# Attention loop of a post-norm transformer layer: value and key projections one head group later, and VectorE's side work set over the four head groups in another order

### What does this kernel compute?

```python
def _L0_attn_ref(x, Wq, Wk, Wv, Wo):          # x: 8 x 256 x 256, 16 heads, 4 key/value groups
    ...
    q = (x @ Wq.T).reshape(B, S, G, rep, D)
    k = (x @ Wk.T).reshape(B, S, G, D)
    v = (x @ Wv.T).reshape(B, S, G, D)
    ...
    scores = jnp.einsum('bqgrd,bkgd->bgrqk', q, k) * scale + bias
    attn = jax.nn.softmax(scores, axis=-1)
    o = jnp.einsum('bgrqk,bkgd->bqgrd', attn, v).reshape(B, S, Hd)
    return o @ Wo.T
...
x = _layernorm(x + _L0_attn_ref(x, L0_attn_Wq, L0_attn_Wk, L0_attn_Wv, L0_attn_Wo), axis=-1)
x = _layernorm(x + _L0_ffn_ref(x, ...), axis=-1)   # router: best 4 of 8 groups, 6 of 32 experts; shared expert
return x
```

### Which lines change?

`project_kv` goes from unit 2 of head group 0 to unit 1 of head group 1 (for item 0, one group later each), and the copies and splits that read its result go with it. On VectorE the query split, the two inversions of the row totals, the two norms and the router pieces get other places. The inversion's wait for the turned row totals (`l_turned`) stands ahead of the reciprocal, and a running count replaces the fixed numbers of `l_step`.

```diff
@@ -13,6 +13,7 @@
 
 
 from contextlib import ExitStack
+from itertools import count
 
 import concourse.bass as bass
 from concourse import mybir
@@ -634,7 +635,7 @@
                             turn_probs(b, g, u)
                         if (g, u) == (at_g, 1) and two_ahead:
                             project_q(b + 2, par, h + 1)
-                        if (g, u) == (at_g, 2) and ahead:
+                        if (g, u) == (at_g + 1, 1) and ahead:
                             project_kv(b + 1, o, True, two_ahead)
                         if (g, u) == ((3, 0) if ahead else (2, 1)) and two_behind:
                             ranks(b - 2, par)
@@ -890,7 +891,7 @@
                             exps(b + 1, o, 0, u)
                         if (g, u) == (at_g, 2) and two_ahead:
                             split_q(b + 2)
-                        if (g, u) == (at_g, 3):
+                        if (g, u) == (at_g + 1, 2):
                             if ahead:
                                 copy_v(b + 1, o)
                             if two_ahead:
@@ -1048,14 +1049,16 @@
                 dve.wait_ge(pt_copied, 12 * b + 3 * g + 2)
                 dve.tensor_copy(pT1[g][:].rearrange("p r t -> p (r t)"), T_BANK[3 * g % 2][:]).then_inc(pt_copied, 1)
 
+            l_steps = count(1)
+
             def invert(b, par, pp):
 
                 n = 2 * b + pp
                 dve.wait_ge(probs_ready, 32 * b + 16 * pp + 16)
                 need(dve, l_wide_ready, n)
+                need(dve, l_turned, n)
                 dve.reciprocal(l_inv[:], row_sum[par][:, pp].rearrange("p q h -> p (q h)")).then_inc(l_step, 1)
-                dve.wait_ge(l_step, 2 * n + 1)
-                need(dve, l_turned, n)
+                dve.wait_ge(l_step, next(l_steps))
                 dve.tensor_copy(l_wide[:].rearrange("p q (h d) -> p (q h) d", d=HD),
                                 l_inv[:].unsqueeze(2).to_broadcast([P, 4 * REP, HD])).then_inc(l_wide_ready, 1)
 
@@ -1067,7 +1070,7 @@
                     need(dve, wo_done, b - 1)
                 need(dve, normed, n)
                 dve.tensor_copy(l_rows[:], O_BANK[:, SEQ:2 * SEQ]).then_inc(l_step, 1)
-                dve.wait_ge(l_step, 2 * n + 2)
+                dve.wait_ge(l_step, next(l_steps))
                 dve.tensor_tensor(attn_T[par][:, pp, :], O_BANK[:, 0:SEQ], l_rows[:], ALU.mult).then_inc(normed, 1)
 
             def ln_stats(b, par, h):
@@ -1204,8 +1207,8 @@
                     op(24, dve.scalar_tensor_tensor(position[b % ROW_BUFS][:], top_idx[:, :, 0:TOPK], float(REGION), rank[:],
                                                     ALU.mult, ALU.add))
 
-            AT_UNIT = {(0, 1): (0,), (0, 2): (1,), (0, 3): (2,), (1, 1): (3,), (1, 2): (4, 5),
-                       (1, 3): (6,), (2, 0): (7, 8), (2, 2): (9,), (3, 1): (10,), (3, 2): (11,)}
+            AT_UNIT = {(0, 1): (0,), (0, 2): (1, 2), (0, 3): (3, 4), (1, 2): (5, 6),
+                       (1, 3): (7,), (2, 0): (8,), (2, 2): (9,), (3, 1): (10,), (3, 2): (11,)}
 
             LAST_AT_UNIT = {(0, 1): (0,), (0, 2): (1,), (0, 3): (2, 3), (1, 1): (4, 5), (1, 2): (6,),
                             (1, 3): (7, 8), (2, 0): (9,), (2, 2): (10,), (2, 3): (11,)}
@@ -1220,11 +1223,13 @@
                             bias_max(b + 1, 0, u)
                         if u == 3 and g in VECTOR_COPIES:
                             copy_pt1(b, g)
-                        if (g, u) == (at_g, 3) and two_ahead:
+                        if (g, u) == (0, 0) and one_behind:
+                            invert(b - 1, o, 1)
+                        if (g, u) == (at_g + 1, 0) and two_ahead:
                             split_q(b + 2)
-                        if (g, u) == (1, 0) and one_behind:
+                        if (g, u) == (1, 1) and one_behind:
                             norm(b - 1, o, 1)
-                        if (g, u) == (at_g + 1, 0) and two_ahead:
+                        if (g, u) == (at_g + 1, 3) and two_ahead:
                             split_k(b + 2)
                         if (g, u) == (2, 1) and one_behind:
                             ln_stats(b - 1, o, h - 1 + par)
@@ -1235,11 +1240,11 @@
                         if two_behind:
                             for piece in (AT_UNIT if ahead else LAST_AT_UNIT).get((g, u), ()):
                                 router_piece(b - 2, par, piece)
-                        if (g, u) == (1, 3):
+                        if (g, u) == (1, 0):
                             invert(b, par, 0)
-                        if (g, u) == (3, 0):
+                        if (g, u) == (3, 3):
                             norm(b, par, 0)
-                        if (g, u) == (3, 3):
+                        if (g, u) == (3, 3) and not ahead:
                             invert(b, par, 1)
 
             def keep_k_odd(b):
```

### What does the profiler show before the change?

One profiled execution on the slowest core, in us unless ns is written; L12 is line 12 of the kernel. 1 busy time (PEld: TensorE's weight loads), 2 busy tenths in 40 slices (PEclk: granted clock), 3 DMA queues, 4 the chain that ended last, 5 costly groups with the idle time before them and its releaser, 6 DMA issues.

```text
span 518.6 us, 13097 instructions
## 1 busy us (share of the span) xinstructions
PE 460.6 (89%) x3250; PEld 381.1 (73%) x3251; DVE 366.9 (71%) x1710; ACT 319.5 (62%) x1087; POOL 236.3 (46%) x254
## 2 busy tenths in 40 slices
PE   5999987888787888898879999999999999999983
PEld 3676675767575666544478999999999999998762
DVE  4555769797979899876446777777777777760774
ACT  2898998989898989341035655555555556552034
POOL 5200000717171736577616576666666666573000
PEclk9999999989899989999979999999999999999998
DMA  6537656759697539999669755555555555424994
GB/s 210 189 85 152 147 142 144 202 144 260 157 231 189 169 124 282 273 408 416 263 172 287 222 155 157 154 166 159 157 159 157 164 165 171 125 49 159 421 413 142
DMA packets 61036, 102.94 MB, mean 198 GB/s; under 512 B 9013, under 2 KB 44858, under 8 KB 59840
## 3 DMA queue, kind: packets, MB, share of 16 engines
q1 hardware_dynamic: 45792, 69.64, 45.8%
q0 software_dynamic: 10752, 26.13, 15.5%
q10 hardware_dynamic: 4448, 6.65, 4.3%
HBM read 60.62 MB, written 41.76 MB: 197 GB/s over the span
## 4 chain that ended last, share of the span: by engine, by line
PE 55%; DVE 14%; DMA 8%; issue 7%; POOL 7%; ACT 6%; SPq 1%; DVEq 0%; POOLq 0%; ACTq 0%
PE bank L741 21%; PE bank L750 12%; POOL routed L1469 7%; DVE s_neg L1040 6%; DMA expert_w<-expert_out 5%; PE bank L545 4%; ACT probs L847 4%; PE bank L731 3%; PE bank L509 3%; PE bank L559 3%; PE bank L576 2%; DMA xg_all<-routed 2%; PE bank L528 2%; ACT pT L858 1%; PE bank L522 1%
## 5 line engine op out<-in xcount | busy, mean ns | idle before, releaser
L1485 POOL DMA_INDIRECT expert_out<-rows,out_row x128 | 131.7, 1029 | 82.9 <-issue 58.3
L1469 POOL DMA_INDIRECT routed<-rows,position x96 | 93.3, 972 | 139.7 <-DVE position L1204 111.3
L847 ACT ACTIVATE probs<-s_neg,m_neg 128x128 f32<-128x128 f32 (+1 forms) x256 | 114.0, 450 | 13.9 <-DVE m_neg L1040 12.7
L1040 DVE CUSTOM_DVE_ANT_0 s_neg<-bank,bias_sb 128x128 f32<-128x128 f32 (+1 forms) x256 | 79.6, 350 | 24.9 <-PE bank L545 21.0
L750 PE MATMUL bank<-expert_w,ea 128*128 x256 | 85.8, 417 | 4.2 <-DVE ea L1363 3.1
L956 ACT ACTIVATE eg<-bank 128x128 f32<-128x128 f32 x128 | 35.5, 277 | 83.1 <-PE bank L741 82.4
L741 PEld LDWEIGHTS bank<-x1T,xn_both 128*128 128x128 f32 x512 | 68.3, 195 | 3.7 <-issue 0.5
L741 PE MATMUL bank<-x1T,xn_both 128*128 128x128 f32 x512 | 69.2, 279 | 0.1
L963 ACT ACTIVATE rows<-bank,pick 128x256 f32<-128x256 f32 x128 | 60.0, 469 | 3.3 <-DVE out_row L1376 3.0
L545 PE MATMUL bank<-k_pack,q_pack 128*128 128x256 f32 x96 | 44.3, 461 | 19.8 <-DVE m_neg L1040 19.8
L858 ACT ACTIVATE pT<-bank 128x512 f32<-128x512 f32 x96 | 55.8, 583 | 1.6 <-PE bank L559 1.6
(11 more groups left out here) (180 smaller groups left out, 816.8 us busy)
## 6 DMA issues: line engine op xcount, KB each, us to landing
xg_all<-routed SPq DMA_DIRECT2D x128, 137.5 KB, 2.4
expert_w<-expert_out SPq DMA_DIRECT2D x16, 768.0 KB, 10.9
expert_w<-expert_weights SPq DMA_DIRECT2D x9, 1024.0 KB, 23.5
q_pack<-q_scratch SPq DMA_DIRECT2D x24, 256.0 KB, 4.6
routed<-empty SPq DMA_DIRECT2D x8, 550.0 KB, 13.2
k_pack<-k_scratch SPq DMA_DIRECT2D x12, 256.0 KB, 6.6
expert_w<-expert_weights ACTq DMA_DIRECT2D x8, 384.0 KB, 4.0
xt<-xT SPq DMA_DIRECT2D x8, 256.0 KB
```

Of the source, the lines that this page charges most:

```text
L847: act.activation(probs[g % 2][qb][:, 2 * pair + r, :], s_neg[u][:, r, 0:n], ACT.Exp, bias=m_neg[:, u, r:r + 1], scale=-1.0, accum_out=row_ ...
L1040: dve.tensor_tensor_reduce(out=s_neg[u][:, r, 0:n], in0=SCORES[u][:, n * r:n * r + n], in1=bias_sb[:, REP * g + 2 * pair + r, SEQ - n:SEQ] ...
L1469: pool.indirect_dma_start(routed, bass.IndirectOffsetOnAxis(ap=position[b % ROW_BUFS][:, t, j:j + 1], axis=0), rows[b % ROW_BUFS][:, t, :] ...
L1485: pool.indirect_dma_start(expert_out, bass.IndirectOffsetOnAxis(ap=out_row[:, k:k + 1], axis=0), ey[k], None, bounds_check=TOKENS * TOPK - ...
```

### How fast was the old version?

| | |
|---|---|
| time, median of 3 runs (lowest to highest) | 519.65 us (519.53 to 523.75) |
| profiled execution: its own time / its span | 520.44 us / 518.6 us |
| busy share of the span: TensorE (PE) / its weight loads (PEld) | 89% / 73% |
| busy share: VectorE (DVE) / ScalarE (ACT) / GpSimd (POOL) | 71% / 62% / 46% |
| mean granted TensorE clock, as a share of full speed | 0.977 |
| bias and row maximum, L1040, all 256 | 79.6 us busy, 350 ns each |
| exponential, L847, all 256 | 114.0 us busy, 450 ns each |

### Did it help?

The kernel now needs 1.6% less time.

| | before | after |
|---|---|---|
| time, median of 6 runs each, taken together | 520.24 us | 512.78 us |
| ratio of after to before, 95% interval | | 0.9841 (0.9804 to 0.9877) |
| profiled execution: its own time / its span | 520.44 / 518.6 us | 511.54 / 509.7 us |
| layer norm's first operation of the last item (`resid`) starts at | 217.48 us | 210.58 us |

One run of the kernel after, at 641.21 us with a mean granted clock of 0.658, was disturbed and is not in the ratio; the median of the other five is 512.73. By the ratio, which goes by the means, the kernel is 1.6% faster, 8.3 us of 520.24; between the two medians lie 7.5 us. Of the 8.9 us between the two spans 6.9 lie in the attention loop (217.48 - 210.58).

A forecast was written before the change was run, and what follows sets the result against it. No engine was taken as always full: TensorE sets the pace in head group 0, VectorE from group 1 on. Six items at 1.3 us save 8 us, 519.65 - 8 = 511.5 us rounded, range 506 to 517 us.

The forecast's parts named there:

- TensorE sets the pace in head group 0, and 1.76 us of projections leave that stretch: Attention loop, head group 0: value and key projections, 0.84 + 0.92 = 1.76 us, move from late TensorE into group 1's idle time.
- VectorE's router pieces fill its idle time of group 0, and then VectorE binds throughout: Head group 0: router pieces enter VectorE's idle time, 2.31 us per item, which takes most of the gain before VectorE binds.
- 1.3 us per item, in six items: Attention loop: 1.3 us of the 1.76 estimated as kept, since the inversion awaits the turned totals; 6 x 1.3 = 8 us.
- The way to the other side: Group 1: projections delay VectorE's layer norm and scores by half their length, 0.9 us in six items, 525 us; slower 0.09.
- The store and reload of the keys have slack: Attention loop: the store and reload of keys start later, but have the better part of an item as slack.

### Why was the prediction right?

The forecast was 511.5 us, from 506 to 517, and the measured median is 512.78.

**The main cause.** In the attention loop an item with a query projection takes VectorE's own work, about 22.4 us, plus the time that VectorE stands idle in head group 0. The change cut that idle time from 2.83 to 0.72 us in an undisturbed item, one with TensorE's clock at full over its query projection, and the item went from 25.33 to 23.04 us. This was tried from both sides: with the projections moved alone an item had 1.64 us of idle VectorE and took 23.90 us, with VectorE's order alone 1.75 and 24.21, and two extra copies of 0.53 us on VectorE in the changed kernel made one undisturbed item 0.44 us and the next 0.8 us longer with the idle time unchanged.

**The step: TensorE sets the pace in head group 0, and 1.76 us of projections leave that stretch.** Right. With the projections moved alone the kernel took 514.94 us, ratio 0.9892, 5.6 us faster and the larger part of the gain. The wait that went is the 1.19 us of VectorE before the norm, the division by the row totals, since the products with the values now end before VectorE comes for them.

**The step: VectorE's router pieces fill its idle time of group 0, and then VectorE binds throughout.** Right for the items with a query projection at full clock, but for 0.72 us in which VectorE still waits for scores behind that projection. VectorE's order alone gave 3.1 us (517.99 us, ratio 0.9940), and 5.6 + 3.1 = 8.7 us is close to the 8.3 us of both. The parts of that order depend on one another: with only the router pieces back at their old places, the inversion of the row totals waited 0.68 us for ScalarE's row sums and an item took 24.11 us; with only the inversions, norms and the query split back, the query split waited 0.51 us for ScalarE and an item took 24.08 us.

**The step: 1.3 us per item, in six items.** The total came out near, 8 us against 8.3 by the ratio and 7.5 between the medians, but in part by luck: two wrong sizes offset each other, and of the 8.9 us between the two profiled executions the loop gave only 6.9. The estimate was cut down from the projections' 1.76 us because the inversion would wait for the same turned totals as the norm had; with both parts in place it does not wait there in an undisturbed item, since TensorE is done by then. And VectorE's order took away 0.92 us of other waits: 0.51 us of the query split for ScalarE, which the forecast did not count, by its new place, and 0.41 us of the wait before the bias by the router pieces. So an undisturbed item gained 2.3 us. Against that the items are not alike. Only two of the four periods from 57 to 152 us gained that much. In the other two TensorE's clock stood at half over the query projection, which then took 2.84 and 2.96 us on the chain in place of 1.73. In these periods VectorE's wait behind it was 2.29 and 2.40 us in place of 0.7; the second took 24.66 us, so 1.6 us of the gain was given back. In the periods without a query projection the inversion's new place waits 0.76 and 0.77 us for ScalarE; one of them gained 1.04 us, the other lost 0.80 us. The term that was mis-sized is thus the gain of one item, 1.3 us forecast, and 2.3, 0.8 to 0.9, 1.04 or -0.80 us measured by kind of item, with 0.40 us in all ahead of 57 us.

**The step: The way to the other side: the projections meet the output projection in group 1 and hold back the layer norm.** It did not happen. In an undisturbed item the output projection started at 100.68 us and lasted 1.89 us, and the layer norm's first operation followed at 104.50 us with no idle VectorE before it.

**The step: The store and reload of the keys have slack.** Nothing in the trace of the kernel after from 60 to 205 us speaks against it: no wait of VectorE, ScalarE or TensorE in that stretch is put down to a DMA.

**Open.** About 2.0 us of the difference between the two profiled executions lie behind the loop, in code that was not changed; that stretch varies by about as much, 299.6 to 301.9 us, between the traces of the six other kernels. Why TensorE's clock falls in some items and not in others of the same order was not settled: a try with extra matmuls near TensorE's idle stretches, which they overfilled, ran into half clock for twice as long and took 523.6 us.

### What carries over to other kernels?

When several engines trade the pace within one period, add up the idle time of the engine that has the most work in it. Period less idle is the floor that its own work sets, and here the waits taken away from it, 2.11 us, came back in full: the period fell by 2.29. Then check by adding work to that engine that the period grows. Here work that made a late engine later was moved to where that engine waited, and the busiest engine's side work was put where it had waited; each part alone gave its share, and both together nearly the sum. Look at the items at the ends of the loop by themselves: a place that is right for the full items can wait in those that have less work in front of it.

### What did the runs show of the hardware that was not expected?

In the kernel before, the half clock lay at 109 to 113 us, over the products with the values, and at 133 to 137 us, both where VectorE set the pace; those periods took 25.56 and 25.33 us, against 25.33 without a fall. In the kernel after, falls of about the same length, 3 to 4 us, lay over the query projection in two periods of 24.34 and 24.66 us; the periods on either side of the second took 23.0. So a fall of the same length costs next to nothing or over a microsecond, by what stands under it. With the clock at full over all four query projections, in the run with inversions, norms and query split back, the profiled execution took 511.62 us though its undisturbed items were 1.0 us longer than the changed kernel's; its other runs went up to 517.36 us.
